# A decoder layer's batch loop: q, k, v two turns ahead, as runs of single-pass products with residues

### Which function is being tuned?

```python
x = x + attn(layernorm(x))            # 16 batches, 112 tokens, 256 channels, 16 heads of 16
x = x + xattn(x, ctx)                 # rmsnorm, product with W_in, plus a depooled scan of the context
x = x + ffn(layernorm(x))             # 8 experts, each takes its 224 best tokens

def attn(x):                          # causal linear attention
    q, k, v = x @ Wq.T, x @ Wk.T, x @ Wv.T
    q, k = rope(q), rope(k)
    q, k = elu(q) + 1, elu(k) + 1
    # per head, over time: KV += k (x) v;  K_sum += k;  y = (q KV) / max(q K_sum, 1e-6)
    return y @ Wo.T
```

### Which lines change?

The slots now begin at -3: x of batch k+3 is normalised in slot k, and q, k, v of batch k+2 are formed there. Each of these products becomes three runs of float32r products. ScalarE makes the high parts of x and of the weights, VectorE the residues of the weights (once), GpSimd the residue of x (per batch). The first and third normalisations of a batch move from VectorE to ScalarE, with a shift that GpSimd computes in one more small instruction. The denominators of batch k+1 are worked out in slot k, `vp` has four buffers instead of two, the order within the slots changes on all engines, and the hardware loop covers slots 2 to 9.

```diff
-SLOT0, FIRST, LAST, SLOT1 = -2, 2, 14, B + 2
+SLOT0, FIRST, LAST, SLOT1 = -3, 2, 10, B + 2
...
-        vp = sb("vp", [T, 2, H, 2, DH])
+        vp = sb("vp", [T, STEP, H, 2, DH])
...
# GpSimd, norm_power
+                if n != 1:
+                    pool.wait_ge(rstd_ready[n], b + 1)
+                    pool.sem_inc(pool_passed, 1)
+                    pool.tensor_scalar(shifted[:, n, j:j + 1], mv[:, n, j, 0:1], rstd[:, n, j:j + 1], -1.0, ALU.mult, ALU.mult).then_inc(shifted_ready[n], 1)
# GpSimd, slot
                 if has(k - 2):
                     norm_power(2, k - 2, (j + 2) % STEP, EPS_LN)
+                if has(k + 2):
+                    flat = "p k t -> p (k t)"
+                    pool.wait_ge(xnT_ready, k + 3)
+                    pool.tensor_tensor(xnT_lo[:, j % 2].rearrange(flat), xnT[:, j % 2].rearrange(flat), xnT_hi[:, j % 2].rearrange(flat).bitcast(F32),
+                                       ALU.subtract).then_inc(xnT_lo_ready, 1)
                 if has(k - 1):
                     norm_power(1, k - 1, (j + 3) % STEP, EPS_LN * EPS_RMS / (1 + EPS_RMS))
+                if has(k + 3):
+                    norm_power(0, k + 3, (j + 3) % STEP, EPS_LN)
                 if has(k + 2):
-                    norm_power(0, k + 2, (j + 2) % STEP, EPS_LN)
-                if has(k + 1):
-                    pool.wait_ge(rope_done, k + 2)
-                    pool.tensor_tensor(rot[:, (j + 1) % 2], rot_a[:, (j + 1) % 2], rot_b[:, (j + 1) % 2], ALU.add).then_inc(rot_ready, 1)
+                    pool.wait_ge(rope_done, k + 3)
+                    pool.tensor_tensor(rot[:, j % 2], rot_a[:, j % 2], rot_b[:, j % 2], ALU.add).then_inc(rot_ready, 1)
# ScalarE
+            def normalise(n, b, r, dst):
+                act.wait_ge(shifted_ready[n], b + 1)
+                act.sem_inc(act_passed, 1)
+                act.activation(dst, xs[:, b, :], ACT.Identity, scale=rstd[:, n, r:r + 1], bias=shifted[:, n, r:r + 1]).then_inc(n_ready[n], 1)
...
+                if has(k + 2):
+                    act.wait_ge(t1_full, k + 3)
+                    act.activation(xnT_hi[:, p].rearrange("p k t -> p (k t)"), tp[0][:, 0:KD * T], ACT.Copy).then_inc(xnT_hi_ready, 1)
+                    act.activation(xnT[:, p].rearrange("p k t -> p (k t)"), tp[0][:, 0:KD * T], ACT.Copy).then_inc(xnT_ready, 1)
# TensorE, slot: q and k (v likewise, after the scores)
+                if has(k + 2):
...
+                    for c in range(KD):
...
+                        pe.matmul(mm[0][0:T, 0:2 * D], xnT_hi[:, p, c, :], wqkv_hi[:, c, 0:2 * D], start=(c == 0), stop=False)
+                    for c in range(KD):
...
+                        pe.matmul(mm[0][0:T, 0:2 * D], xnT_hi[:, p, c, :], wqkv_lo[:, c, 0:2 * D], start=False, stop=False)
+                    need(pe, xnT_lo_ready, k + 3)
+                    for c in range(KD):
+                        last = pe.matmul(mm[0][0:T, 0:2 * D], xnT_lo[:, p, c, :], wqkv_hi[:, c, 0:2 * D], start=False, stop=(c == KD - 1))
+                    last.then_inc(qk_full, 1)
...
-                    if half == 0 and has(k + 1):
-
-                        need(pe, phi_ready, k + 2)
-                        need(pe, sm_ready, (k + 1) * 4)
-                        pe.matmul(sc[0][0:T, 0:D], causal, phi[:, (j + 1) % 2, D:2 * D], start=True, stop=True).then_inc(ksum_full, 1)
# VectorE, slot: statistics and second normalisation
+                    bn_stats(0, k + 3, (j + 3) % STEP)
+                    bn_aggr(0, k + 3, (j + 3) % STEP)
                 if has(k - 1):
-                    bn_aggr(1, k - 1, (j + 3) % STEP)
-                if has(k + 2):
-                    bn_aggr(0, k + 2, r)
-                if has(k - 2):
-                    b, r = k - 2, (j + 2) % STEP
-                    dve.wait_ge(st_rows[r], 16 * (b // STEP + 1) if isinstance(b, int) else (b - r + STEP) * (16 // STEP))
-                    normalise(2, b, r, xr[:, r, 0:D])
+                    normalise(1, k - 1, (j + 3) % STEP, xn[:, 1, (j + 3) % STEP, :])
```

More of the change, by code:

```diff
@@ L172, in decoder_layer @@
         wqkv = sb("wqkv", [128, KD, 3 * D])
+        wqkv_hi = sb("wqkv_hi", [128, KD, 3 * D], F32R)
+        wqkv_lo = sb("wqkv_lo", [128, KD, 3 * D], F32R)
         wo = sb("wo", [128, KD, D])
@@ L196, in decoder_layer @@
         rstd = sb("rstd", [T, 3, STEP])
+        shifted = sb("shifted", [T, 3, STEP])
         xn = sb("xn", [T, 2, STEP, D])
         xnT = sb("xnT", [128, 2, KD, T])
+        xnT_hi = sb("xnT_hi", [128, 2, KD, T], F32R)
+        xnT_lo = sb("xnT_lo", [128, 2, KD, T], F32R)
         rot_a = sb("rot_a", [T, 2, 2 * D])
@@ L299, in decoder_layer @@
         rstd_ready = [sem(f"rstd_ready_{i}") for i in range(3)]
+        shifted_ready = [sem(f"shifted_ready_{i}") for i in range(3)]
+        wqkv_hi_ready, wqkv_lo_ready, xnT_hi_ready, xnT_lo_ready = (
+            sem(n) for n in ("wqkv_hi_ready", "wqkv_lo_ready", "xnT_hi_ready", "xnT_lo_ready"))
         n_ready = [sem(f"n_ready_{i}") for i in range(3)]
@@ L485, in _ @@
             act.activation(ident_b[:], ident, ACT.Copy).then_inc(ident_ready, 1)
+            def normalise(n, b, r, dst):
+                act.wait_ge(shifted_ready[n], b + 1)
+                act.sem_inc(act_passed, 1)
+                act.activation(dst, xs[:, b, :], ACT.Identity, scale=rstd[:, n, r:r + 1], bias=shifted[:, n, r:r + 1]).then_inc(n_ready[n], 1)
             def slot(k, j):
[L488 to L495, removed]
+                p = j % 2
+                if isinstance(k, int) and k == SLOT0:
+                    act.wait_ge(ld_qkv, 16)
+                    for c in range(KD):
+                        act.activation(wqkv_hi[:, c, 0:2 * D], wqkv[:, c, 0:2 * D], ACT.Copy).then_inc(wqkv_hi_ready, 1)
                 if has(k):
-                    p = j % 2
                     act.wait_ge(tqk_full, k + 1)
@@ L503, in slot @@
                     act.activation(kT[:, p].rearrange("p c t -> p (c t)"), tp[1][:, 2 * T:4 * T], ACT.Copy).then_inc(kT_ready, 1)
+                if has(k + 2):
+                    act.wait_ge(t1_full, k + 3)
+                    act.activation(xnT_hi[:, p].rearrange("p k t -> p (k t)"), tp[0][:, 0:KD * T], ACT.Copy).then_inc(xnT_hi_ready, 1)
+                    act.activation(xnT[:, p].rearrange("p k t -> p (k t)"), tp[0][:, 0:KD * T], ACT.Copy).then_inc(xnT_ready, 1)
+                if isinstance(k, int) and k == -2:
+                    for c in range(KD):
+                        act.activation(wqkv_hi[:, c, 2 * D:3 * D], wqkv[:, c, 2 * D:3 * D], ACT.Copy).then_inc(wqkv_hi_ready, 1)
+                if has(k - 1):
+                    act.wait_ge(dep_full, k)
+                    act.activation(dep[0:T, (j + 1) % 2, :], tp[1][0:T, 0:T], ACT.Copy).then_inc(dep_ready, 1)
                 if has(k):
@@ L507, in slot @@
                     act.activation(is_end[:], tp[0][0:T, 0:T], ACT.Sign).then_inc(ends_read, 1)
[L508 to L516, removed]
+                if has(k - 2):
+                    b, r = k - 2, (j + 2) % STEP
+                    act.wait_ge(st_rows[r], 16 * (b // STEP + 1) if isinstance(b, int) else (b - r + STEP) * (16 // STEP))
+                    normalise(2, b, r, xr[:, r, 0:D])
                 if has(k):
@@ L520, in slot @@
                 if has(k - 1):
-                    p = (j + 1) % 2
                     act.wait_ge(t2_full, k)
-                    act.activation(x1nT[:, p].rearrange("p k t -> p (k t)"), tp[0][:, 0:KD * T], ACT.Copy).then_inc(x1nT_ready, 1)
+                    act.activation(x1nT[:, (j + 1) % 2].rearrange("p k t -> p (k t)"), tp[0][:, 0:KD * T], ACT.Copy).then_inc(x1nT_ready, 1)
                 if has(k - 2):
-                    p = j % 2
                     act.wait_ge(t3_full, k - 1)
                     act.activation(x2nT[:, p].rearrange("p k t -> p (k t)"), tp[1][:, 0:KD * T], ACT.Copy).then_inc(x2nT_ready, 1)
-                if has(k + 1):
-                    p = (j + 1) % 2
-                    act.wait_ge(rot_ready, k + 2)
+                if has(k + 2):
+                    if isinstance(k, int) and k == -2:
+                        act.wait_ge(vzero_ready, 1)
+                    act.wait_ge(v_full, k + 3)
+                    for e in range(2):
+                        act.activation(vp[:, (j + 2) % STEP].rearrange("t (a e) f d -> t a e f d", e=2)[:, :, e, e, :],
+                                       mm[1][0:T, 0:D].rearrange("t (a e d) -> t a e d", e=2, d=DH)[:, :, e, :], ACT.Copy).then_inc(v_ready, 1)
+                if has(k + 3) and not (isinstance(k, int) and k == SLOT0):
+                    normalise(0, k + 3, (j + 3) % STEP, xn[:, 0, (j + 3) % STEP, :])
+                if has(k + 2):
+                    act.wait_ge(rot_ready, k + 3)
                     act.activation(neg[:, p], rot[:, p], ACT.Relu, scale=-1.0).then_inc(neg_ready, 1)
-                    act.wait_ge(neg_ready, k + 2)
+                    act.wait_ge(neg_ready, k + 3)
```

(149 more changed lines are left out.)

25 lines of the change are left out of this document (4 added, 21 removed).

### Where does the old version spend its time?

The page is one execution under the profiler, slowest core; times in us unless marked ns, Lnnn a source line. Parts: engine busy times, 40 slices in busy tenths (PEclk is TensorE's granted clock), DMA queues, the critical chain, the costliest instruction groups (busy, mean ns, idle before and its releaser), DMA issues.

```text
span 363.1 us, 7187 instructions
## 1 busy us (share of the span) xinstructions
PE 299.7 (83%) x2287; PEld 221.6 (61%) x2287; DVE 277.7 (76%) x765; ACT 183.3 (50%) x495; POOL 161.4 (44%) x214
## 2 busy tenths in 40 slices
PE   2497999999999999999998752116899999999993
PEld 1144556666656666666655531113389999999992
DVE  2858799899989999899988734779158877887761
ACT  2114444454545544454545314563077797777960
POOL 3214564457555664457545420000444567555343
PEclk9859999999999999999999955555699999999998
DMA  7998002201111011101100000000116787777522
GB/s 242 271 322 298 0 13 55 54 12 41 52 51 39 12 51 51 51 13 38 51 26 27 28 21 19 0 1 0 52 28 214 197 264 197 228 240 203 133 25 25
DMA packets 23441, 33.09 MB, mean 91 GB/s; under 512 B 2440, under 2 KB 18572, under 8 KB 23308
## 3 DMA queue, kind: packets, MB, share of 16 engines
q1 hardware_dynamic: 20572, 29.08, 26.3%
q0 software_dynamic: 2848, 3.75, 5.9%
HBM read 27.26 MB, written 5.56 MB: 90 GB/s over the span
## 4 chain that ended last, share of the span: by engine, by line
PE 51%; DVE 24%; POOL 8%; issue 7%; ACT 6%; DMA 1%; POOLq 1%; DVEq 0%
POOL rot L437 5%; PE mm L735 4%; PE mm L824 4%; PE sc L810 4%; PE sc L812 4%; PE sc L811 4%; PE mm L825 4%; PE mm L826 4%; DVE phi L1023 3%; PE sc L743 3%; DVE hits L1067 3%; PE mm L748 3%; PE mm L663 3%; ACT ex L534 3%; ACT neg L532 3%
## 5 line engine op out<-in xcount | busy, mean ns | idle before, releaser
L421 POOL TENSOR_SCALAR spread<-mv 112x1 f32<-112x1 f32 x48 | 13.8, 287 | 86.5 <-DVE mv L918 85.4
L477 POOL DMA_INDIRECT out<-yo,idx x16 | 33.2, 2077 | 41.0 <-DVE yo L1158 38.9
L463 POOL DMA_INDIRECT xg<-rows,idx x16 | 19.8, 1240 | 47.3 <-DVE idx L1129 39.2
L824 PE MATMUL mm<-w_hi,h_hi 128*112 128x256 f32 x128 | 36.6, 286 | 0.0
L825 PE MATMUL mm<-w_lo,h_hi 128*112 128x256 f32 x128 | 35.8, 280 | 0.0
L826 PE MATMUL mm<-w_hi,h_lo 128*112 128x256 f32 x128 | 35.8, 279 | 0.0
L1018 DVE TENSOR_TENSOR sm<-sc,tab 112x448 f32<-112x448 f32 x64 | 35.6, 618 | 0.2
L810 PE MATMUL sc<-x_hi,w_hi 128*128 128x224 f32 x128 | 35.1, 274 | 0.5 <-DVE x_lo L1137 0.5
L811 PE MATMUL sc<-x_lo,w_hi 128*128 128x224 f32 x128 | 35.1, 275 | 0.0
L812 PE MATMUL sc<-x_hi,w_lo 128*128 128x224 f32 x128 | 35.1, 274 | 0.0
L423 POOL TENSOR_TENSOR rstd<-spread,tab 112x1 f32<-112x1 f32 x48 | 32.1, 669 | 4.0
(11 more groups left out here) (192 smaller groups left out, 827.5 us busy)
## 6 DMA issues: line engine op xcount, KB each, us to landing
w1s<-w SPq DMA_DIRECT2D x8, 1024.0 KB, 6.6
w2s<-w SPq DMA_DIRECT2D x8, 1024.0 KB, 5.6
cx<-ctx_patches SPq DMA_DIRECT2D x16, 224.0 KB, 2.9
rows<-xr SPq DMA_DIRECT2D x16, 115.5 KB, 1.9
out<-xs SPq DMA_DIRECT2D x16, 112.0 KB, 2.5
xs<-x SPq DMA_DIRECT2D x3, 448.0 KB, 7.9
b2r<-b SPq DMA_DIRECT2D x1, 896.0 KB, 11.6
wqkv<-wqkvT SPq DMA_DIRECT2D x1, 768.0 KB, 4.7
```

The source lines that it names most:

```text
L477: pool.indirect_dma_start(out_rows, bass.IndirectOffsetOnAxis(ap=idx[:, h, e:e + 1], axis=0), yo[:, e % EU, h, :], None, compute_op=ALU.ad ...
L824: pe.matmul(got, h_hi[:, c, t], w2_hi[:, s, c, :], start=(c == 0), stop=False)
```

### What were the times without the change?

| | |
|---|---|
| time, median of 3 runs | 366.52 us (365.68 to 367.44) |
| the profiled execution | 365.38 us, span 363.1 us |
| TensorE busy | 299.7 us (83%), 2287 instructions |
| VectorE busy | 277.7 us (76%) |
| ScalarE busy | 183.3 us (50%) |
| GpSimd busy | 161.4 us (44%) |
| chain that ended last | TensorE 51%, VectorE 24%, GpSimd 8%, issue 7%, ScalarE 6% |

### What happened to the run time?

New time over old: 0.9645, so faster.

The changed kernel takes 353.22 us (median of 4 runs, 351.91 to 354.66) against 366.10 us (365.33 to 367.44) before: a ratio of 0.9645, 95% interval 0.9586 to 0.9705. The profiled execution took 351.93 us with a span of 349.9 us, 13.2 us less than the 363.1 us of before.

What follows compares the result with a forecast made beforehand. The prediction took TensorE and VectorE to bound a turn of about 10.6 us: 1.0 us less in some 16 turns, 16 us, against about 3 us for weight splitting and filling, making 353.5 us, range 344 to 363.

Steps and rivals of the forecast that it cites:

- The path leaves the turn: Batch loop: rotation to key sum, through GpSimd's 1.38 us sum and ScalarE's two passes, leaves the turn; 11.62 to about 10.6 us.
- The new turn bound by TensorE and VectorE: Batch loop after the change: a turn of about 10.6 us, with TensorE near 10.8 us and VectorE about 9.8 us.
- VectorE's 0.8 us: Batch loop: two of three normalisations, 0.406 and 0.412 us, move from VectorE to ScalarE, leaving VectorE about 9.8 us per turn.
- TensorE's 0.4 us: Products of q, k, v on TensorE: twelve single-pass products take 2.2 us per turn instead of 2.6, 0.4 less.
- GpSimd has room: Batch loop: GpSimd, about half idle at 21.55 of 40 us, has room for a subtraction and two tiny instructions.
- The slower side: Mid-turn, VectorE waits for GpSimd; at 0.9 us per turn beyond the gain, about 370 us; chance of slower 0.11.
- Filling and end: Around the loop: splitting the weights before the first product and one more filling turn cost about 3 us, against 16 gained.

### Why the time came out as predicted, and which of its reasons did not

The change made the kernel 12.9 us faster, 366.10 to 353.22 us (ratio 0.9645); 353.5 us had been predicted. The main cause is the lead of two turns with its order: with it alone, the normalisations left on VectorE and q, k, v left in float32, the kernel took 352.29 us where the kernel before took 365.37 us on the same chip (ratio 0.9628). The other two parts of the change together added nothing to that. In the profiled executions they act on the turn of the loop, and against each other:

| all with the lead | q, k, v in float32 | q, k, v in float32r with residues |
|---|---|---|
| normalisations on VectorE | turn 10.75 us, time 352.29 us | 11.24 us, 360.49 us |
| normalisations on ScalarE | 10.28 us, 351.90 us | 10.52 us, 353.22 us (the change) |

**The path leaves the turn: right, but not the whole of it.** The prediction said that the path from rotation to the key sum, with GpSimd's 1.38 us sum and ScalarE's two passes in series, lay in the turn and that the lead takes it out. The turn went from 11.62 to 10.52 us (10.6 predicted). That VectorE's list alone did not set the old turn is shown by one kernel: the two normalisations moved to ScalarE in the kernel before took 0.82 us of work off VectorE, the turn went only to 11.53 us and the time to 361.78 us, VectorE waiting more for elu (4.8 instead of 3.6 us in 120 us of the loop) and newly for q and k (2.6 us). A second kernel shows less: the patch scan, moved to where it takes 0.38 instead of 0.80 us, gave 365.76 us, nothing, but the comparison behind the scan then took 0.625 instead of 0.278 us, so VectorE's list was hardly lighter. About 5 us of the gain need no lead: with the key sum behind the product with v as well, the kernel before takes 360.54 us. Rotation and elu are out of that kernel's chain too, and its turn is still 11.27 us, with the denominators in series between the key sum and the scores. The lead takes these a turn ahead as well, a step that the prediction did not name.

**The new turn bound by TensorE and VectorE: not with the residues.** With the lead, the normalisations on ScalarE and q, k, v in float32, the chain of a turn stays on TensorE but for 0.5 us. In the changed kernel GpSimd's powers for the normalisations and its residue of x stand in the chain of every turn from 60 to 175 us, followed by the rotation in some turns and by TensorE's list in others.

**VectorE's 0.8 us: half of it in the turn, none shown in the time.** The prediction counted the two normalisations as a removal from one of two binding engines. Put back to VectorE in a kernel with the lead and float32 products, they lengthen the turn by 0.47 us; the time goes from 351.90 us (349.01 to 352.59) to 352.29 us (351.60 to 352.51), within the spread of either. The two profiled executions, 349.01 and 352.30 us, do differ; four runs of each do not settle it.

**TensorE's 0.4 us, the step that failed outright.** The single-pass products of q, k, v were to cost 2.2 us instead of 2.6, a wide one priced at twice 0.124 us, after the experts' narrower ones. In the changed kernel's trace the first four wide ones start at 114.37 and end about 115.5, 0.29 us each, and the six with their wait for the residue take 2.03 us to the first score, where two float32 products take 1.86 us. v takes 0.72 us instead of 0.88. That makes 2.75 us against 2.74 in float32, and with q, k, v back in float32 the changed kernel took 351.90 us: the runs save nothing. TensorE's busy time did fall, from 11.2 to 9.75 us a turn, but it is 9.7 us with float32 products too.

**"GpSimd has room": wrong.** GpSimd is busy only 7.6 us of 10.52, but its residue of x and its powers for the normalisations stand in the chain, and its residue holds VectorE up. VectorE's normalised q takes 0.676 us in the changed kernel and 0.393 us with q, k, v in float32, and the turns there are 10.52 and 10.28 us; how much of these 0.24 us is VectorE's longer instruction, and how much the wait for the residue itself, was not taken apart. With the normalisations back on VectorE the same residue falls on another instruction, a maximum of 112x16 elements, which takes 0.855 us instead of 0.174, and there it is seen in the chain: 0.59 us pass behind the maximum instead of 0.09, and the turn is 11.24 us instead of 10.75. That kernel takes 360.49 us, and 352.29 us without float32r. So the two parts that added nothing together are no harmless pair: the float32r runs cost 8.2 us in one company and 1.3 us, within the spread, in the other.

**The slower side.** It was said that VectorE might wait for GpSimd in the middle of each turn. As a wait this hardly came: VectorE waits 1.5 us in all for the powers in 120 us of the loop. It came as longer instructions instead, and as TensorE's wait for the residue (2.5 us in the same stretch). The price put on it does not add up: 0.9 us in some 16 turns on top of 353.5 us would be about 368 us, not 370.

**Filling and end.** Predicted were 16 us gained in the loop and 3 us lost around it. Read from the first to the last masked score, the gain is 19.7 us; the first scores come 6.9 us later. The split of the weights is not what delays them: with float32 products and no split the first rotation starts 0.86 us earlier (11.71 instead of 12.57 us), but the second at 22.24 us instead of 22.32, and the first scores at 35.1 us instead of 34.6. The delay is the filling turn, 9.75 us (12.57 to 22.32). In return the last turns, which have no q, k, v to form, are short: 8.8 and 8.6 us between the sums on VectorE (175.33, 184.14, 192.71). That the sum held is luck: both terms were too small by about 4 us.

### What carries over to other kernels?

Where two engines look 90% full and a chain runs through four of them, first ask what the turn waits for in series: a lighter engine in a closed chain mostly waits longer, as in the kernel before, where 0.82 us of work taken off VectorE shortened the turn by 0.09 us. Put what is long and in series (rotation, elu, denominators) a turn further ahead, and count the filling turn against the shorter last turns. Before work goes to an idle GpSimd, look at which VectorE instructions will run beside it, since their time is part of its price; when one of them is moved away, look at which takes its place, as the comparison behind the patch scan did. Price a single-pass product by a row of the same width.

### What did the runs show of the hardware?

A VectorE instruction took 1.7 to 4.9 times its own time beside a GpSimd instruction with two tensors in SBUF: the patch scan 0.796 us beside GpSimd's product of the context and 0.381 us away from it, the comparison behind the scan 0.625 us beside the same product and 0.278 us away from it, and beside the residue of x the maximum of 112x16 elements 0.855 us (0.174 without it) and the normalised q 0.676 us (0.393). The time shows as the instruction's own duration, not as a wait. The masked scores, which read one operand from PSUM, run beside GpSimd's 1.37 us rotation sum and keep their 0.61 to 0.62 us. The Trainium skill, page "SBUF — State Buffer", section "Who interferes with whom", says that VectorE and GpSimd share a pair of ports as an exclusive lock, which VectorE's instructions with two SBUF inputs meet when GpSimd's reads SBUF, and its single-input ones in a two-port mode; these durations and the unchanged scores agree with it. `phi` does not: with two operands in SBUF it takes 0.78 us in the kernel before, against 0.68 us with nothing beside it (in the filling, at 17.62), though GpSimd's product of the context with a scalar begins 0.24 us before it and runs for 0.95 us; had it waited for the end of that product, it would have taken about 1.4 us. GpSimd can lose as well: where `phi` began 0.08 us ahead (at 153.15 in the changed kernel), that product took 1.43 us.

Single-pass float32r products of 512 columns came at about 0.29 us each and those of 256 columns at 0.12 us (six in 0.72 us), where one float32 product takes 0.9 us at 512 columns and 0.44 us at 256: three passes of residues are no cheaper than float32 in the wide case.
